# First causal attention of a four-layer network: layer norms and rank-one weight updates moved to its beginning, the feed-forward network cut into small pieces in each sequence's stream

### What does this kernel compute?

```python
# attention: 16 heads of 8
scores = q @ k.T / sqrt(8) + alibi, causal;  out = softmax(scores) @ v @ w_out + b_out
# network: even, odd = rows 1,3,..15 and 2,4,..16 of this sequence's xn
m1 = (even[:, :4, :, None] * odd[:, :4, None, :]).reshape(Bx, Hx, Dx)
m2 = (even[:, 4:, :, None] * odd[:, 4:, None, :]).reshape(Bx, Dx, Hx)
h = x @ W1.T + scale * x @ m1.T + b1
h = gelu(h)                       # 512 wide
out = h @ W2.T + scale * h @ m2.T + b2
```

### Which lines change?

- **Norms.** All four norms of layer 1 stand in the prelude, two and two, interleaved stage by stage (sequences 0 and 1 first, 2 and 3 after sequence 0's parts). Centring and scaling go from POOL to VectorE. `xn`, `xnT` and the statistics have a buffer for each sequence. Squares go to `gate` and `attT`, which are free then.
- **Rank-one updates.** Rows of sequence 0 by SP after its norm; rows of the other three in one pair of DMAs, issued by ScalarE when all norms are done (`("rows", 1)`), with the transposed copies behind it. One scaling for the three. All eight outers in the prelude; `w1`, `w2` for each sequence. The outer of W2 is 4 matmuls of 128 columns, written with a stride, instead of 16 of 32. Rows live in `hT` and `prob`, so the first Exp waits for the last outer.
- **Network.** Every sequence has it at steps 52 to 94 of its own stream, the first too. An up is read out by ScalarE alone with its bias (Identity); one Gelu per half works on all of `hT` in place (1 x 2048 columns); a down is one event per 128 tokens: a short bias matmul and 4 matmuls, then a 128-column copy. 19 events instead of 11.
- **Loads.** Only groups 0 and 1 are loaded in the prelude, group 2 at step 4.
- **Second attention.** `base` and its loads and store move to its prelude. Weights and rotary tables are loaded during layer 2's norm of sequence 1, so the attention has no loads of its own to wait for.

```diff
-        def norm_events(b):
-            return [("ln_sum", b), ("ln_centre", b), ("ln_square", b), ("ln_var", b), ("ln_std", b), ("ln_norm", b),
-                    ("ln_turn", b, 0), ("ln_turn", b, 1)]
+        def norm_events(bs, first=()):
+            stages = ("ln_sum", "ln_centre", "ln_square", "ln_var", "ln_std", "ln_norm")
+            return [(stages[k - j], b) for k in range(len(stages) + len(bs) - 1) for j, b in enumerate(bs) if 0 <= k - j < len(stages)]
...
         def lora_events(b):
-            out = [("rows", b), ("even", b), ("outer", b, 0), ("outer", b, 1)]
+            out = []
             for half in range(2):
-                for m in range(0, CH, 2):
-                    out.append([("up", b, half, m), ("up", b, half, m + 1), ("gelu", b, half, m)])
-                out.append([("down", b, half)])
-            return [v if isinstance(v, list) else [v] for v in out + [("gate", b)]]
+                out += [("up", b, half, m) for m in range(CH)] + [("gelu", b, half)] + [("down", b, half, t) for t in range(NT // 2)]
+            return out + [("gate", b)]
...
-        prelude = (norm_events(0) if alibi else []) + part_events(0)
-        prelude += [("base", 0)] if alibi else []
-        prelude += [("load", G) for G in range(NQ)] + (sum(lora_events(0), []) + [("base_store", 0)] if alibi else [])
+        others = range(1, BATCH)
+        if alibi:
+            prelude = norm_events([0, 1]) + [("rows", 0)] + turn_events(0) + part_events(0) + [("even", 0)] + outer_events(0)
+            prelude += norm_events([2, 3]) + [("rows", 1)] + sum((turn_events(b) for b in others), []) + [("even", 1)]
+            prelude += sum((outer_events(b) for b in others), []) + [("load", 0), ("load", 1)]
+        else:
+            prelude = part_events(0) + [("base", 0), ("load", 0), ("load", 1), ("base_store", 0)]
         for b in range(BATCH):
             base = NG * STEPS * b
             if b:
                 spread(back_events(b - 1), base + 7, base + 15)
-                if alibi:
-                    spread(lora_events(b), base + 52, base + 94)
+            if alibi:
+                spread(lora_events(b), base + 52, base + 94)
             if b + 1 < BATCH:
-                if alibi:
-                    spread(norm_events(b + 1), base + 2, base + 20)
                 spread(part_events(b + 1), base + 20, base + 52)
+        placed_at.append((4, ("load", 2)))
...
                         elif kind == "outer":
                             _, b, which = e
                             slot = ring(e)
+                            odd, even = rows_at(b)
+                            pe.wait_ge(even_s, min(b, 1) + 1)
                             if which == 0:
-                                pe.wait_ge(even_s, b + 1)
                                 for k in range(4):
                                     ins = pe.matmul(slot[:, k * P:(k + 1) * P], odd[:, k], even[:, k], start=True, stop=True)
                             else:
-                                for r in range(CH):
-                                    for k in range(4):
-                                        ins = pe.matmul(slot[:, r * P + k * 32:r * P + (k + 1) * 32], odd[:, 4 + k], even[:, 4 + k, r:D:CH],
-                                                        start=True, stop=True)
+                                by_row = slot[:].rearrange("p (r k i) -> p k r i", r=CH, k=4)
+                                for k in range(4):
+                                    ins = pe.matmul(by_row[:, k], odd[:, 4 + k], even[:, 4 + k].rearrange("o (i r) -> o r i", r=CH),
+                                                    start=True, stop=True)
...
                         elif kind == "down":
-                            _, b, half = e
+                            _, b, half, t = e
                             slot = ring(e)
                             pe.wait_ge(*freed_of(("outer", b, 1)))
-                            pe.wait_ge(*freed_of(("up", b, half, CH - 1)))
-                            pe.matmul(slot[:].rearrange("p (t d) -> p t d", d=D), ones3[:],
-                                      B["l1_b2"].unsqueeze(1).to_broadcast([PARTS, NT // 2, D]), start=True, stop=False)
-                            for t in range(NT // 2):
-                                for m in range(CH):
-                                    ins = pe.matmul(slot[:, t * P:(t + 1) * P], hT[:, m, t * P:(t + 1) * P], w2[:, m],
-                                                    start=False, stop=(t, m) == (NT // 2 - 1, CH - 1))
+                            pe.wait_ge(gelu_s, 2 * b + half + 1)
+                            pe.matmul(slot[:, 0:D], ones3[:], B["l1_b2"], start=True, stop=False)
+                            for m in range(CH):
+                                ins = pe.matmul(slot[:, 0:D], hT[:, m, t * P:(t + 1) * P], w2[:, b, m], start=False, stop=m == CH - 1)
...
-                            if alibi and (v, pair) == (2, 0):
+                            if not alibi and (v, pair) == (2, 0):
                                 act.wait_ge(base_stored, 16)
+                            if alibi and s == 0:
+                                act.wait_ge(ring_made, ring_at[("outer", BATCH - 1, 1)] + 1)
...
+                        elif e == ("rows", 1):
+                            act.wait_ge(ln_norm, 2 * BATCH)
+                            for i in range(2):
+                                act.dma_start(rows_1[:, i], xn_all[2 - i:17:2, 1:, 0]).then_inc(rows_loaded[1], 16)
...
+                        elif kind == "up":
+                            _, b, half, m = e
+                            if (b, half) == (0, 0):
+                                act.wait_ge(ring_made, ring_at[("outer", 0, 1)] + 1)
+                            else:
+                                act.wait_ge(ring_made, ring_at[("down", b, 0, NT // 2 - 1) if half else ("down", b - 1, 1, NT // 2 - 1)] + 1)
+                            act.activation(hT[:, m], slot[:], ACT.Identity, bias=W["l1_b1"][:, m:m + 1]).then_inc(ring_a, 1)
                         elif kind == "gelu":
-                            _, b, half, m0 = e
-                            for m in (m0, m0 + 1):
-                                up = ("up", b, half, m)
-                                act.wait_ge(ring_made, ring_at[up] + 1)
-                                if half or b:
-                                    act.wait_ge(ring_made, ring_at[("down", b, 0) if half else ("down", b - 1, 1)] + 1)
-                                act.activation(hT[:, m], slot_of(up)[:], ACT.Gelu, bias=W["l1_b1"][:, m:m + 1]).then_inc(ring_a, 1)
+                            _, b, half = e
+                            act.wait_ge(*freed_of(("up", b, half, CH - 1)))
+                            act.activation(hT[:], hT[:], ACT.Gelu).then_inc(gelu_s, 1)
...
-        with layer():
-            for q in seqs:
-                layer_norm(f"n2{q.b}_", q, () if q.b else first)
-            route("r2_", xnT_all, W["l2_router"], B["l2_rbias"], W["rank32"], TOPK, slots, experts, shares)
         with ExitStack() as c2:
-            loads = weights(c2, [("l2_wqkv", [P, 5 * D]), ("l2_bqk", [P, 4]), ("l2_wo", [P, D])])
+            second = weights(c2, [("l2_wqkv", [P, 5 * D]), ("l2_bqk", [P, 4]), ("l2_wo", [P, D]), ("rope_cos", [P, T]), ("rope_sin", [P, T])])
             with layer():
-                attention_layer(2, seqs, loads, slots)
+                for q in seqs:
+                    layer_norm(f"n2{q.b}_", q, (first, second)[q.b] if q.b < 2 else ())
+                route("r2_", xnT_all, W["l2_router"], B["l2_rbias"], W["rank32"], TOPK, slots, experts, shares)
+            with layer():
+                attention_layer(2, seqs, (), slots)
```

More of the change, by code:

```diff
@@ L1341, in attention_layer @@
                 own, l3_b2 = (free[0:1, i * E3 * D:(i + 1) * E3 * D].rearrange("p (e d) -> p e d", e=E3) for i in (CH, CH + 1))
-            else:
-                rope = [sb(c, f"{n}rope{i}", [P, T]) for i in range(2)]
-                turned_f = sb(c, n + "turned", [P, 2, HALF])
             qring = [ps(c, f"{n}mx{i}", [P, HALF]) for i in range(NR)]
@@ L1380, in att_of, with rows_at @@
                 return att2[:, b % 2] if alibi else seqs[b].s_att
-            n_w = len(loads) + (0 if alibi else 2)
+            n_w = len(loads)
+            def rows_at(b):
+                return [(rows_1[:, i, :, b - 1] if b else rows_0[:, i, :, 0]) for i in range(2)]
             n_pads = NQ * 2 * (2 if alibi else 1)
@@ L1554, in _ @@
                             s = at[e]
-                            if alibi and s == 0:
+                            if not alibi and s == 0:
                                 pe.wait_ge(base_s, 1)
```

135 lines of the change are left out of this document (62 added, 73 removed).

### What did one profiled run look like?

One profiled execution on the slowest core, in us unless ns is written; L12 is line 12 of the kernel. 1 busy time (PEld: TensorE's weight loads), 2 busy tenths in 40 slices (PEclk: granted clock), 3 DMA queues, 4 the chain that ended last, 5 costly groups with the idle time before them and its releaser, 6 DMA issues. The chain is left out here.

```text
span 2802.9 us, 44739 instructions
## 1 busy us (share of the span) xinstructions
PE 2125.4 (76%) x15650; PEld 1171.5 (42%) x15650; DVE 1648.8 (59%) x3376; ACT 1248.1 (45%) x1901; POOL 725.2 (26%) x870
## 2 busy tenths in 40 slices
PE   3787788884888888888752288988887898776474
PEld 1455555562333333333331123333332786455274
DVE  6667676652588747648237387878884343554202
ACT  2344343331366656566530036666666343332143
POOL 1325343452010101000000213233322113663422
PEclk8789888886699979889755579999999899896598
DMA  2111200004021210201000313131320995110076
GB/s 62 39 54 54 47 2 2 2 1 124 2 60 37 64 20 14 71 13 26 1 1 0 89 23 86 40 87 39 87 53 18 286 326 170 42 41 22 31 273 202
DMA packets 159143, 183.05 MB, mean 65 GB/s; under 512 B 28142, under 2 KB 119439, under 8 KB 158826
## 3 DMA queue, kind: packets, MB, share of 16 engines
q1 hardware_dynamic: 118132, 134.75, 17.2%
q0 software_dynamic: 13696, 32.02, 3.7%
q10 hardware_dynamic: 27126, 13.75, 1.7%
HBM read 115.11 MB, written 64.79 MB: 64 GB/s over the span
## 5 line engine op out<-in xcount | busy, mean ns | idle before, releaser
L1781 DVE TENSOR_REDUCE a_mpart<-a_mx 128x1 f32<-128x512 f32 (+3 forms) x1280 | 733.2, 630 | 241.7 <-PE a_mx L1535 170.0
L1690 ACT ACTIVATE a_prob<-a_st 128x1024 f32<-128x1024 f32 (+3 forms) x768 | 609.3, 811 | 431.4 <-PE a_st L1570 301.2
L1532 PE MATMUL a_mx<-a_ka,a_qa 48*128 48x512 bf16 (+7 forms) x1536 | 385.2, 357 | 116.1 <-DVE a_mpart L1781 59.8
L1565 PE MATMUL a_st<-a_qa,a_ka 54*128 54x512 bf16 (+7 forms) x1536 | 344.7, 350 | 33.6 <-ACT a_prob L1690 30.7
L1585 PE MATMUL a_acc<-a_prob,a_v_aug 128*9 128x512 f32 (+3 forms) x3072 | 344.1, 526 | 0.6 <-ACT a_osb L1697 0.4
L1532 PEld LDWEIGHTS a_mx<-a_ka,a_qa 51*128 51x128 bf16 (+1 forms) x1536 | 120.6, 97 | 444.9 <-DVE a_mpart L1781 245.1
L1465 POOL DMA_INDIRECT x_rows<-l_xn,l_slots x128 | 125.1, 977 | 361.3 <-ACT a_prob L1690 351.9
L1535 PE MATMUL a_mx<-tri_row,tri_col 64*128 64x128 bf16 x1024 | 168.9, 231 | 0.0
L2121 PE MATMUL t_psu<-t_xsT,t_w 128*128 128x128 f32 x960 | 151.5, 292 | 21.1 <-DMA t_w<-in_l_experts 15.1
L1570 PE MATMUL a_st<-tri_col,tri_row 64*128 64x128 bf16 x1024 | 158.9, 225 | 0.0
L2005 POOL DMA_INDIRECT b_back<-y_rows,l_slots x128 | 132.3, 1033 | 71.7 <-issue 36.3
(11 more groups left out here) (447 smaller groups left out, 4063.3 us busy)
## 6 DMA issues: line engine op xcount, KB each, us to landing
t_w<-in_l_experts SPq DMA_DIRECT2D x160, 192.0 KB, 4.2
t_w<-in_l_experts SPq DMA_DIRECT2D x40, 514.0 KB
x_rows<-zeros SPq DMA_DIRECT2D x25, 512.0 KB, 3.6
q_parts_dram<-a_parts SPq DMA_DIRECT2D x48, 256.0 KB
k_parts_dram<-a_parts SPq DMA_DIRECT2D x48, 256.0 KB
a_qa<-q_parts_dram SPq DMA_DIRECT2D x64, 192.0 KB
a_ka<-k_parts_dram SPq DMA_DIRECT2D x64, 192.0 KB
t_xs<-x_rows ACTq DMA_DIRECT2D x40, 256.0 KB, 5.0
```

The lines of the kernel that those rows point to most:

```text
L1532: ins = pe.matmul(to, qa[G % NQ][r, k0 + k, qi * P:(qi + 1) * P], ka[G % NQ][r, k0 + k, lo:hi], start=k == 0, stop=not last_piece, skip_gr ...
L1565: ins = pe.matmul(sring[s % 2][:, side, lo:HALF], ka[G % NQ][r, pair, j * P:(j + 1) * P], qa[G % NQ][r, pair, ch * HALF + lo:(ch + 1) * HA ...
L1690: act.activation(prob[:, v % NP_, 2 * pair:2 * pair + 2, lo:HALF], sring[s % 2][:, :, lo:HALF], ACT.Exp, scale=1.0 if alibi else scale).th ...
L1781: dve.tensor_reduce(here, slot[:, 0:per * width].rearrange("p (k w) -> p k w", k=per), X, ALU.max).then_inc(ring_v, 1)
```

### How long did it take before?

| | us |
|---|---|
| runs | 2809.82, 2795.14, 2789.01, median 2795.14 |
| profiled execution | 2804.59 |
| its span, first to last instruction | 2802.9 |
| mean granted TensorE clock over the span | 0.843 |
| PE, DVE, ACT, POOL busy, share of the span | 76%, 59%, 45%, 26% |

### What happened to the run time?

New time over old: 0.966, so faster.

| | before | after |
|---|---|---|
| median of the runs, us | 2798.5 (4 runs, beside those of after) | 2701.7 (2698.8 to 2707.5, 4 runs) |
| ratio, 95% interval | | 0.966, 0.963 to 0.969 |
| span of the profiled execution, us | 2802.9 | 2697.1 |
| mean granted clock | 0.843 | 0.862 |
| PE, DVE, ACT, POOL busy | 76%, 59%, 45%, 26% | 77%, 61%, 46%, 26% |

What follows compares the result with a forecast made beforehand. Plain stretches tie TensorE and VectorE; the network lengthens the others, mostly by waiting and the lower clock after it. 15 + 38 + 24 + 8 + 109.7 - 112 = 83 us gained, median 2712, range 2678 to 2758.

Steps and rivals of the forecast that it cites:

- The signs: Trace landmarks listed beforehand as showing the forecast right, such as first maximum near 701 and first Exp near 717.
- Norms, 15: Steps 0 to 20 of the first three sequences: norms out of the stream gain 15 us, ends 8 and 18.
- Rank-one updates, 38: Steps 52 to 66: moving rows, even and outers out gains 14.9 us twice and 8 in the fourth, 38 us.
- Beginning, 24: Before the first attention's stream: first maximum moves from 725 to 701, gain 24 us, ends 18 and 30.
- Second attention, 8: Start of the second attention: loading rope and weights earlier gains 8.6 less 0.7, 8 us, ends 5 and 9.
- The network, 112 against 109.7: Steps 52 to 94: four networks in pieces at 28 us each, 112, against 109.7 for the three before.
- Its stalls of Gelu (4.5 to 5): In each network: two TensorE stalls of 2 to 2.5 us, one per Gelu block, 4.5 to 5 together.
- the forecast's own rule: Network's clock term: 24 us at 1.2 GHz cost about 13, half of themselves; three of five gaps cost 7 to 8.
- A: Network pieces cost as much as the old form or more, 35 to 45 us each; 2740 to 2780; chance 0.20.
- C: Clock stays at 1.2 GHz through steps 52 to 96; some 65 us per network, 65 slower, 2860; chance 0.04.
- B: Network stalls vanish into the two-step lead, clock stays 1.00; 16 to 20 us each, 2665 to 2680; chance 0.12.
- D: The beginning gives nothing, turns and rows' DMA jam, first maximum stays at 725; 59 us gained, 2736; chance 0.04.

Runs made afterwards that it cites:

- the last experiment: The first experiment's kernel with the network's seven items at steps 67 to 94, 3.8 steps apart, instead of steps 52 to 94: 2697.2 us, 0.9675.
- the first experiment: Changed kernel, network in old form (two ups, two Gelus from PSUM, four times; two whole-half downs), ScalarE not waiting at the ups' place: 2678.2 us, 0.9585.

### Why was the prediction right, point by point?

The time came out 10 us under the forecast of 2712, inside the range, for nearly the reasons given. Part of the hit is luck: the three stretches that changed gained 91.4 us where 83 were forecast, and the code that didn't change moved by 14.4 between the two profiled executions. The signs: first maximum 692.6 (701 forecast), first Exp 708.7 (717), steps 52 to 96 in 80.5, 78.8, 79.0 and 71.2 us (82, three times, and 73), last Exp of the first attention 90 us earlier (75), 84 of them after the layer's start.

The windows of the second sequence, steps 36 to 96, one kernel to a fence (columns as above). No network:

```profile
904.20:982.70 78.50, 69.78 (x698) 26.86 (x697) 64.51 (x146) 53.61 (x72) 4.62 (x4) 0.98 0.25 64
```

The changed kernel:

```profile
930.00:1032.80 102.80, 89.88 (x786) 37.73 (x785) 65.42 (x146) 71.87 (x96) 4.63 (x4) 0.95 0.19 49
```

Old form, six steps apart, without the wait:

```profile
918.40:1014.50 96.10, 85.61 (x781) 36.46 (x779) 65.20 (x146) 72.49 (x92) 4.62 (x4) 0.98 0.21 52
```

The same with the wait:

```profile
933.30:1037.70 104.40, 88.62 (x780) 37.30 (x779) 65.91 (x146) 72.31 (x92) 4.62 (x4) 0.95 0.19 48
```

Old form, packed, without the wait (the last experiment):

```profile
922.10:1024.00 101.90, 89.21 (x781) 39.60 (x779) 65.44 (x146) 72.26 (x93) 4.63 (x4) 0.95 0.19 49
```

Before, without updates for this sequence (old form, packed, with the wait):

```profile
946.60:1058.70 112.10, 94.62 (x780) 40.78 (x779) 65.87 (x147) 72.56 (x91) 4.63 (x4) 0.89 0.18 45
```

Before as it was:

```profile
945.90:1072.90 127.00, 107.04 (x820) 45.82 (x819) 67.51 (x149) 72.75 (x91) 4.62 (x4) 0.84 0.15 40
```

**Norms, 15.** 18.7 by the windows of the two traces, 15 to 19 with the scatter of the first one; no kernel has the norms alone moved. Steps 0 to 20 of the second sequence take 29.1 ("near 30").

**Rank-one updates, 38.** 37.1, shown by the kernel without them; by sequence 15.0, 13.2 and 8.9 (forecast 14.9, 14.9 and 8).

**Beginning, 24.** 26.5 at the first Exp. The terms, from the layer's start: norms 2 and 3 end after 35.6 us where 37.2 was forecast (the pair of norms 0 and 1 ends after 10.5, not 11.2); from there to the scaling 6.1, not 5.5; the scaling of three times the elements takes 1.8, not 2.2; the six outers take 10.8, not 12.3, since each starts some 1.8 us after the one ahead. The rows came 4.55 us after their issue where 4 was taken, and 1.45 when issued ahead of the loads. The place of that DMA is thus worth 3 us. The Trainium skill (DMA: Bandwidth & Descriptors, "Issuing engines are not separate DMA queues") has the transfers that two engines issue share the DMA engines. The pair of traces agrees: 4.55 against 1.45 us. But the price that the forecast put on it, a wait as behind all the loads, was too high. Moving the outers later gains nothing: the maximum then comes only 7.0 us earlier, and the outers delay the first Exp instead. What binds the maximum there is most likely the operands of group 0; the trace names no releaser. The forecast had said that these operands don't bind, which holds only as long as the outers do.

**Second attention, 8.** 7.6 with the edit undone. The norm block of sequence 1 takes 7.96 us, and 7.90 in the kernel without these loads, where 0.7 was taken for them. The whole stretch, with the base sum in it, is 7.3 us shorter, so no cost of the base sum shows.

**The network, 112 against 109.7.** By the experiments it is 99.7 (24.9 each) against 101.5 for three before (638.2 less 518.0 and 18.7). By steps 66 to 96 alone, less the same steps of the kernel without a network (37.1, 37.1 and 29.7), the three before cost 35.1, 35.1 and 37.3, together 107.5; the two sums differ because the traces' clocks differ in steps 0 to 20 and 52 to 66. Either way the pieces pay for the first sequence's network and little more, as was forecast. The 28 for one was 3 too high. Its stalls of Gelu (4.5 to 5) measured 3.40 and 1.95, more than was taken. Without the loads that cause them a network costs 7.2 less, clock included, where stalls and clock together were priced at 11.5 to 13. So two other terms were mis-sized. One is the clock: by the mean clocks of the four sequences from step 52 on, some 12 us a network were at 1.2 GHz, which is 6 us by the forecast's own rule (half of themselves) where it took 7 to 8. What is left over, some 2 us, falls to TensorE's own work, taken at 14.5; no run measures that by itself.

**What the forecast missed is why the old form was dear.** It read the 1.8 us in the earlier trace rows as Gelu holding a slot "behind a table load", and took the stall for a property of the old form. It is a property of where ScalarE waits. The table of a network's cost (us; the first row from the kernel before, with norms of 18.7 and updates of 37.1 taken off and over three; by steps 66 to 96 alone it would be 35.8 and 26.2):

| | waits for the ups ahead of the load | each Gelu waits for its own up |
|---|---|---|
| packed, kernel before | 33.8 | 23.5 |
| packed, updates outside | not run | 22.8 |
| six steps apart | 27.9 | 18.3 |

The wait costs 10 us a network (9.6 and 10.4), packing 4.5 where nothing else differs. The first row against the third has 6 to 8, but there the updates stand in the stream too. The pieces (24.9) drop the wait and have the room, but their load starts only after the last copy of an up, so it runs beside no up, and they hold ScalarE 4.5 us at a stretch. Against the old form in the same places without its wait they are dearer by 6.7 a network, 27 us in all by the streams: they lose that much of what removing the wait and giving the network room would have brought. That the loads make this difference is supported by the kernel with Tanh for Gelu, where the pieces cost 17.8; it is not shown by itself, since the old form has twice as many loads.

How packing costs its 4.5 can be read from two windows: 101.90 us packed against 96.10 six steps apart, both without the wait. TensorE is busy 3.6 us longer for the same matmuls (89.21 against 85.61), at a mean clock of 0.95 against 0.98; the other 2.2 us are waits, those for VectorE's row maxima above all. By their mean clocks, some 41 us of the windows were at 1.2 GHz before, 25 without updates, 10 six steps apart with the wait or packed without it, and 4 with neither.

**Rivals.** A (35 to 45 a network) and C (slower) fell: the slots freed by ScalarE cost 0.7 us and the clock stayed at 0.93 to 0.94 in the second sequence. C's 65 us a network does not come out of its own terms either: 80 less 54.5, and 33, are 58.5, so 39 us slower and not 65. B (16 to 20 a network, clock at 1.00) fell as well, with 3.40 and 1.95 us of stalls left. D (first maximum at 725) fell at 692.6.

The kernels that end up fastest are not the changed one (2702 us) but those with the old form, without the early wait, in the new places: 2678 us, and 2671 and 2665 with Silu by Tanh and the rows on SyncE.

What stays open: why the same instructions get more time at 1.2 GHz in one execution than in another, and which half of the edit to the wait, the earlier load or the earlier first Gelu, brings the gain.

### What carries over to other kernels?

Before a function is moved or cut up because an engine stalls on it, look where that engine waits: a wait placed ahead of an activation that needs a new table holds back the load, which could have run beside the producer. Between blocks that hold an engine, leave it time to catch up (six steps instead of 3.8 were worth 4.5 us a network here). Judge a change by landmarks inside a stretch, and set the stretches whose code didn't change beside them.

### What did the runs show of the hardware?

- A table load (1.28 us) ran while the activation behind it still waited for its operand: it started at 939.47, while the two ups ran from 939.51 to 941.50. Where the engine had a wait of its own ahead, the load started at 1004.88, after the second up.
- Tanh needs no table load beside Exp. The Trainium skill (ScalarE: Activation LUTs, "Table sets: the hidden batching unit") lists the two in one set; the trace agrees, and a network is 7.2 us cheaper with Tanh in Gelu's place.
- GpSimd's pass over 128x1024 elements took 2.36 us, ScalarE's Tanh of as many 1.06.
- The rows of a pair of small DMAs (48 rows of 512 bytes) were usable 1.45 us after their issue when ahead of twelve loads in the same queue, 4.55 when another engine issued those loads at the same time.
- The same 4361 matmuls took 471.6 to 482.0 us of TensorE in different executions, with the mean granted clock at 0.96 and 0.94, and the stretch 529.1 to 538.9.
- TensorE's granted clock fell to 1.2 GHz after some single waits and not after others: low from 1006.6 to 1010.0 in the first experiment's trace, after a wait of 2.20 us, and 1.00 throughout 957 to 972 in that of the old form with its wait, with waits of 1.79 and 1.67 us in it.
